# Score tiles of a batch's second group computed in its first group, items of the scans at equal distances

## The diff under test

The 16 score tiles of group 1 of batches 1 to 3 (and their maxima's turn, negation and transfer) leave the end stretch; they are made in steps 2 to 6 of the same batch's group 0 (batch 0 already made its own in its group 0, in steps 1 to 6). The tables of slots are new: eight items of a body begin 4 to 6 slots apart, with the same pattern of parts (only the first part, the front, differs here and there), the first of a body starts 6 slots ahead of it instead of 3, and the last ends in the fourth slot of the end stretch instead of the second slot of the next body. One slot's turned inputs are asked for ahead of the first body, where the new table for batch 0 needs it.

```diff
@@ -63,11 +63,12 @@
 
 FIRST_ITEMS = 6
 BEFORE = [(-4, -3, -1, 0, 1, 1, 2, 2, 3, 4, 3, 4, 5)] * FIRST_ITEMS
-WITHIN = [(-3, -3, -2, -1, 0, 0, 1, 1, 1, 2, 2, 3, 4), (1, 2, 3, 4, 5, 5, 6, 6, 5, 7, 8, 9, 10),
-          (5, 7, 8, 9, 10, 10, 11, 11, 10, 12, 13, 14, 15), (10, 12, 13, 14, 15, 16, 17, 17, 16, 18, 19, 20, 21),
-          (15, 16, 17, 17, 18, 20, 21, 21, 20, 22, 24, 25, 26), (22, 22, 24, 24, 25, 25, 26, 26, 25, 27, 28, 29, 30),
-          (27, 28, 29, 30, 31, 32, 33, 33, 32, 34, 34, 35, 36), (34, 34, 36, 36, 37, 37, 38, 38, 37, 39, 39, 40, 41)]
-AT_LAST = [(-3, -3, -2, -1, 0, 0, 1, 1, 1, 2, 2, 3, 4), (22, 23, 24, 25, 26, 26, 27, 27, 28, 29, 30, 31, 33)]
+WITHIN = [(-6, -5, -4, -3, -2, -2, -1, -1, -1, 0, 0, 1, 2), (0, 0, 1, 2, 3, 3, 4, 4, 4, 5, 5, 6, 7),
+          (4, 5, 6, 7, 8, 8, 9, 9, 9, 10, 10, 11, 12), (9, 10, 11, 12, 13, 13, 14, 14, 14, 15, 15, 16, 17),
+          (13, 14, 15, 16, 17, 17, 18, 18, 18, 19, 19, 20, 21), (17, 18, 19, 20, 21, 21, 22, 22, 22, 23, 23, 24, 25),
+          (22, 23, 24, 25, 26, 26, 27, 27, 27, 28, 28, 29, 30), (28, 28, 29, 30, 31, 31, 32, 32, 32, 33, 33, 34, 35)]
+AT_FIRST = [(-3, -3, -2, -1, 0, 0, 1, 1, 1, 2, 2, 3, 4)] + WITHIN[1:]
+AT_LAST = [WITHIN[0], (22, 23, 24, 25, 26, 26, 27, 27, 28, 29, 30, 31, 33)]
 
 
 def slot_of(b, s):
@@ -81,7 +82,7 @@
         kinds += [(1, b), (0, b + 2) if b + 2 < B else (1, b + 1)]
     plans = [[4 * n + k for k in row] for n, row in enumerate(BEFORE)]
     for b in range(B):
-        plans += [[slot_of(b, k) for k in row] for row in (WITHIN if b < B - 1 else AT_LAST)]
+        plans += [[slot_of(b, k) for k in row] for row in (AT_LAST if b == B - 1 else WITHIN if b else AT_FIRST)]
     plans[0][:2] = plans[1][:2] = (-1, -1)
     items, n_x = [], 0
     for n, row in enumerate(plans):
@@ -125,7 +126,7 @@
     first, last = 2, STEPS - 2
     if b == g == 0:
         first = 1
-    elif g == 0 or (b == B - 1 and g == G - 1):
+    elif b == B - 1 and g == G - 1:
         return []
     if not first <= step <= last:
         return []
@@ -136,7 +137,7 @@
 
 def turned_ahead(b, g):
 
-    return (g > 0 or b == 0) and (b < B - 1 or g < G - 1)
+    return b < B - 1 or g < G - 1
 
 
 def splats_at(b, g):
@@ -207,6 +208,7 @@
     scores(0, 0, range(SM_N))
     slot(23)
     uses.append(("maxima", 0))
+    slot(slot_of(0, 0))
     for b in range(B):
         for g in range(G):
             for step in range(STEPS):
@@ -226,8 +228,6 @@
         for k in range(4):
             slot(slot_of(b, S_ALL + k))
         if b < B - 1:
-            scores(b, G + 1, range(SM_N))
-            uses.append(("maxima", b * G + G + 1))
             uses += [("keys", b + 1), ("kv", b + 1), ("kv_sums", b + 1)]
         for k in range(4, ENDING):
             slot(slot_of(b, S_ALL + k))
@@ -501,7 +501,6 @@
                     slot_passed(k)
                 if ahead:
                     load_res(b + 1, 0)
-                    move_max(b, G + 1)
                 for k in ends[5:]:
                     slot_passed(k)
 
@@ -825,15 +824,8 @@
                 for k in range(4):
                     turn_inputs(slot_of(b, S_ALL + k))
                 if ahead:
-                    def next_tile(n):
-
-                        i = n - NT * NT // 2
-                        if 0 <= i < SM_N:
-                            score_tile(b, G + 1, i)
-
-                    project_out(b, next_tile)
-                    project_v(b + 1, 1, lambda n: next_tile(NT * NT + n))
-                    turn_maxima(b, G + 1)
+                    project_out(b)
+                    project_v(b + 1, 1)
                     turn_keys(b + 1)
                     splat_values(b + 1)
                 else:
@@ -901,6 +893,7 @@
             project_v(0, 0, first_tiles)
             turn_inputs(23)
             turn_maxima(0, 0)
+            turn_inputs(slot_of(0, 0))
             pe.wait_ge(spare_read, 2)
             for b in range(B):
                 body(b)
@@ -1516,19 +1509,8 @@
                     slot_passed(ends[2])
                     affinities(b + 1, 1)
                     splat_sums(b + 1)
-                    tiles = list(range(SM_N))
-
-                    def tile():
-                        row_max(b, G + 1, tiles.pop(0))
-
-                    tile()
-                    slot_passed(ends[3], tile)
-                    while len(tiles) > SM_N // 2:
-                        tile()
-                    slot_passed(ends[4], tile)
-                    while tiles:
-                        tile()
-                    negate_max(b, G + 1)
+                    slot_passed(ends[3])
+                    slot_passed(ends[4])
                 else:
                     for k in ends[1:5]:
                         slot_passed(k)
```

## The computation

```python
h1 = bi_wkv(r=x, k=fside, v=fside, w1, u1, cond)          # two first-order scans each way, over tokens
q, k, v = heads(h1 @ Wq), heads(h1 @ Wk), heads(h1 @ Wv)
scores = einsum('bhqd,bhkd->bhqk', q, k) / sqrt(32)
std = (softmax(scores) @ v) @ Wo                        # 16 heads, 512 x 512 scores each
# a second, weak attention term over 8 "splats" per head is blended in
x1 = x + blend(std, splat_term)
h2 = bi_wkv(r=x1, k=fside, v=fside, w2, u2, cond)      # sigmoid(r) * num / den
out = x1 + h2 @ (sign(ffn_weight) * alpha).T + bias
```

## Where the time went without the edit

| | |
|---|---|
| time, median of 3 | 809.43 us (806.23 to 812.16) |
| time of the profiled execution | 809.21 us |
| its span | 807.5 us |
| TensorE busy | 681.7 us (84%) |
| VectorE busy | 590.4 us (73%) |
| ScalarE busy | 424.8 us (53%) |
| GpSimd busy | 91.0 us (11%) |
| mean granted TensorE clock | 0.952 of full |

### Its profile

One profiled execution on the slowest core, in us unless ns is written; L12 is line 12 of the kernel. 1 busy time (PEld: TensorE's weight loads), 2 busy tenths in 40 slices (PEclk: granted clock), 3 DMA queues, 4 the chain that ended last, 5 costly groups with the idle time before them and its releaser, 6 DMA issues. The chain is left out here.

```text
span 807.5 us, 8646 instructions
## 1 busy us (share of the span) xinstructions
PE 681.7 (84%) x2970; PEld 295.6 (37%) x2970; DVE 590.4 (73%) x846; ACT 424.8 (53%) x611; POOL 91.0 (11%) x75
## 2 busy tenths in 40 slices
PE   2448869888988988889998997799998997899996
PEld 1224433233333345333333344333333354333344
DVE  3878777876857578987867678978858678856623
ACT  4446354545545453774655454765655454544643
POOL 3142111100000020310000020320000010100000
PEclk9979989789989999899999999899999999899999
DMA  9410340204031320240331320240321320133011
GB/s 256 150 52 27 78 117 14 67 26 105 27 79 27 85 73 15 66 103 27 79 98 34 79 78 14 67 104 14 79 68 38 79 65 1 53 79 80 1 40 52
DMA packets 64475, 52.39 MB, mean 65 GB/s; under 512 B 8240, under 2 KB 49456, under 8 KB 64432
## 3 DMA queue, kind: packets, MB, share of 16 engines
q1 hardware_dynamic: 53728, 47.37, 22.8%
q10 hardware_dynamic: 10704, 4.47, 2.2%
HBM read 22.33 MB, written 4.19 MB: 33 GB/s over the span
## 5 line engine op out<-in xcount | busy, mean ns | idle before, releaser
L1429 DVE TENSOR_REDUCE maxima<-scratch 128x1 f32<-128x512 f32 x256 | 169.8, 684 | 78.0 <-PE scratch L684 74.1
L1112 ACT ACTIVATE probs<-unit 128x1024 f32<-128x1024 f32 x128 | 130.3, 1021 | 146.8 <-PE unit L701 131.0
L684 PE MATMUL scratch<-stack 96*128 96x512 f32 x256 | 130.0, 534 | 27.5 <-DVE maxima L1429 21.7
L717 PE MATMUL mix_v<-probs,v_sb 128*32 128x512 f32 x512 | 143.3, 641 | 10.2 <-ACT probs L1112 9.3
L720 PE MATMUL mix_s<-probs,sum_w 128*32 128x512 f32 x512 | 143.3, 641 | 0.0
L560 POOL TENSOR_TENSOR num<-num,kt_sb 128x512 f32<-128x512 f32 x32 | 51.0, 1594 | 606.1 <-DVE num L1292 606.1
L701 PE MATMUL unit<-stack 97*128 97x512 f32 x256 | 104.6, 494 | 7.5 <-ACT v_sb L1052 4.7
L684 PEld LDWEIGHTS scratch<-stack 96*128 96x128 f32 x256 | 48.2, 190 | 132.0 <-DVE maxima L1429 74.7
L701 PEld LDWEIGHTS unit<-stack 97*128 97x128 f32 x256 | 45.3, 199 | 69.3 <-issue 50.9
L633 PE MATMUL unit<-wv_sb,h_all 128*128 128x512 f32 x128 | 66.0, 614 | 0.0
L621 PE MATMUL unit<-h_all,wq_sb 128*128 128x512 f32 x104 | 58.3, 643 | 4.5 <-DVE ratio L1383 2.4
(11 more groups left out here) (191 smaller groups left out, 1010.7 us busy)
## 6 DMA issues: line engine op xcount, KB each, us to landing
stack<-parts SPq DMA_DIRECT2D x192, 128.0 KB, 2.4
f_in<-in_fside_BxSxS SPq DMA_DIRECT2D x32, 256.0 KB, 3.0
x_in<-in_x SPq DMA_DIRECT2D x16, 256.0 KB, 3.9
x_res<-in_x SPq DMA_DIRECT2D x16, 256.0 KB, 2.9
out<-x ACTq DMA_DIRECT2D x16, 256.0 KB, 2.4
wq_sb<-in_L_attn_Wq SPq DMA_DIRECT2D x1, 1024.0 KB, 6.2
wk_sb<-in_L_attn_Wk SPq DMA_DIRECT2D x1, 1024.0 KB, 8.2
ratio<-in_L_ffn_weight SPq DMA_DIRECT2D x1, 1024.0 KB, 9.3
```

Of the source, the lines that this page charges most:

```text
L684: nc.tensor.matmul(dst[:], head[:, 0, P * t:P * t + P], head[:, 1, :], start=True, stop=True).then_inc(full, 1)
L717: nc.tensor.matmul(mix_v[64 * pr + D * j:64 * pr + D * j + D, :], v_sb[:, t, D * h:D * h + D], probs[:, slot(g, s), j, :], start=(t == 0), ...
L1112: nc.scalar.activation(probs[:, slot(g, s)], use.mem[:], ACT.Exp, scale=SCALE).then_inc(use.free, 1)
L1429: nc.vector.tensor_reduce(maxima[:, g % 2, i:i + 1], use.mem[:], AX.X, ALU.max).then_inc(use.free, 1)
```

## Measured

Run time went up by 3.1%.

The kernel after takes 837.51 us (median of 4 runs, 833.66 to 839.75) against 810.79 us before in the same comparison: ratio 1.0313, 95% interval 1.0263 to 1.0363. The profiled execution took 838.26 us with a span of 836.5 us, 29.0 us more than before.

A forecast was written before the change was run, and what follows sets the result against it. The prediction took TensorE, with gaps, to bound the end stretch and VectorE to bound group 0 after the change. End -8 us and group 0 +5 gave -3 a batch, -9 over three: 801 us, range 788 to 813.

The forecast's parts named there:

- The end stretch gives back 8 us a batch: End stretch of the first three batches: tiles 3 us, waits for maxima 3, earlier gating 2, together -8 us.
- One reading in it: End stretch: two projection products between two tiles take 0.94 of 1.10 us, so a tile costs about 0.2 us.
- Group 0 pays 5 us: Group 0 of the next batch: 32 us of VectorE work in a 27 us stretch, so VectorE bounds it, +5 us.
- 3 us off group 0 for an item that would end earlier: Group 0: the item that spilled over into it, about 3 us of VectorE, now ends in the end stretch.
- Even spacing counted as nothing: Groups 1 to 3: evenly spaced items cost nothing, since these groups keep as many of them.
- The way to the other side: Group 0 pays 11 to 12 us against 8 saved, group 1 held up: about 819 us; slower by over 1%: chance 0.14.

## Review

### Why the prediction was wrong

The prediction was 801 us (788 to 813) and "faster" as its likeliest outcome; the kernel came out at 837.5 us, 3.1% slower.

(Group 0 is a batch's first eight steps, the end its last stretch; score tiles and turned inputs share two PSUM banks, the scratch banks, which VectorE and ScalarE empty.)

The main cause is that the receiving stretch had no room. With the tiles moved alone the kernel took 829.25 us against 812.24 (+17.0 us): group 0 of batches 1 to 3 paid 13.1, 13.8 and 9.0 us for tiles whose leaving made the ends 6.7, 7.2 and 4.2 us shorter. The new tables lose beside it: alone they took 824.57 us (+12.3 us).

**The end stretch gives back 8 us a batch: it held in size.** The 16 tiles leave an end stretch in which TensorE was the limit, and the ends came out 7.9, 6.4 and 6.7 us shorter. (Two of the three next batches start 2.1 us later after it, behind inputs that the new tables have turned ahead of their first score matmul.) One reading in it was wrong without harm: what stands between two tiles is one projection matmul in two records, not two matmuls; the cost left over for a tile, some 0.2 us, is the same.

**Group 0 pays 5 us: this step failed.** It was sized by adding VectorE's busy times (24.1 us, plus 10.9 of reductions, less 3 of an item) and taking their sum, 32 us, for the group's length. With the tiles moved alone VectorE was busy 32.06 us in group 0 of batch 1, but the group took 36.3 us, 13.1 more than before; in the whole change it was busy 26.4 us and the group took 34.9 us. That 32 was met is luck: the 24.1 us were read over 27 us, 4.6 us into the next group, while group 0 alone took 23.2 us with VectorE busy 21.6, and the 32.06 still hold the item that the sum had taken off. A sum of busy times is the least that the stretch can take, and here it was short of the time by 4.2 and 8.5 us. The reductions stand in VectorE's queue between scans, the tiles in TensorE's queue between steps, and two banks link them: TensorE waited 4.1 us for maxima and VectorE 4.3 us for tiles in the same group, each behind other work in its own order. Beside these waits TensorE's clock fell: 17 us at 1.2 GHz in that group instead of 7. That VectorE's time in these reductions is a large part of the cost was shown by shortening them alone from 683 to 218 ns: group 0 of batches 1 and 2 fell from 34.9 and 34.6 to 28.5 and 26.5 us, and the granted clock came back from 0.76 and 0.75 to 0.88 and 1.00. Without the tiles, with the new tables alone, the two groups took 20.5 and 22.9 us, so this accounts for 6.4 of 14.4 us and 8.1 of 11.8; how the rest divides among the tiles on TensorE, the order of the queues and the clock was not shown.

The clock is a smaller cause beside it. The same instructions of group 0 of batch 3 took 22.8 us at the full clock, and 25.7 and 25.1 us in two other kernels with about 7 us at the lower one, so 0.43 and 0.33 us for each. Group 2 of batch 1, with the same items and tiles, took 38.4 us at 1.00 with the new tables alone, 40.1 us at 0.96 in three variants of the kernel after and 41.8 us at 0.92 in the kernel after itself; that is some 3 and 7 us at the lower one, so about 0.5 us for each. The Trainium skill ("TensorE: Matmul & The Clock Gate", Terms) puts the penalty at the throttled time times the share of pulses held back, so half of the time at half clock; the 0.33 to 0.5 measured agree roughly. By the measured values (an estimate) the 10 us more at the lower clock in group 0 of batch 1 are worth 3 to 5 of its 11.7 us.

**The prediction also took 3 us off group 0 for an item that would end earlier.** The work did leave, 32.06 to 26.41 us of VectorE busy in batch 1, but with the tiles in place the group got only 1.4 us shorter for it (36.3 to 34.9), and 3.0 in batch 2 (37.6 to 34.6): where an engine waits on order, its busy time can fall without the stretch falling as much.

**Even spacing counted as nothing: this step failed too.** The argument was that groups 1 to 3 keep as many items as before. They do not in group 2: the new tables draw the items forward, out of the end stretch and group 0. Counted in the tables, two items instead of one begin in group 2's slots, which hold 25 of a body's 104 parts instead of 19; in the trace of batch 1 TensorE turns three inputs there instead of one, and VectorE's busy time in groups 1, 2 and 3 rose by 2.0, 5.9 and 0.8 us (25.7 to 27.7, 25.7 to 31.6, 22.9 to 23.7). Group 1 took that without loss, group 2 did not: it took 41.8 us instead of 33.7, and over four batches group 2 lost nearly 18 us. There, by the new table, the seventh item's inputs, two tiles in batches 0 and 1, are also turned into both scratch banks in the middle of group 2's last score tiles, and ScalarE empties them late. With that turning (the item's front) one slot later, behind the tiles, the kernel took 829.86 us, about 7 us less by the ratios to before, and group 2 of batch 1 fell from 41.8 to 36.9 us. Of these 4.9 us the front's place is worth 1.5 by itself, since with the new tables alone the group had the same waits and took 38.4 us at the full clock; the rest goes with the clock (0.92 against 1.00). This is the part of the tables' cost that a run accounts for. The 3 us of group 2 that remain in batch 1, the 5 us in batch 0 (VectorE busy 36.3 us instead of 28.7), and the 3 us of group 3 of batch 0 stand beside the added work; that it is their cause was not shown.

**The way to the other side** named as strongest, the 10.9 us of reductions coming on top whole for about 819 us, was nearly what group 0 did in batches 1 and 2 (+11.7 and +10.8 us; +3.2 in batch 3). The rest of that rival did not happen: group 1 was not held up (33.4 to 33.1 us).

### What to carry to other kernels

Before moving work from one stretch to another, ask of the receiving stretch which engines hand each other results through few buffers, and where in each queue the new work stands; adding busy times gives a lower bound, and here a stretch in which two engines were busy 86 and 93% had no room for it. When a schedule table is made regular, count the parts that fall into each stretch (here 25 instead of 19 in group 2), and check what each entry shares (here two scratch banks) with the work around its new slot. And when a stretch starts to wait on TensorE's partner, count the clock in: the Trainium skill ("Perfetto Trace Analysis", Matmul Optimizations) asks for matmuls back to back because the engine's power follows its use, and the 0.76 granted in group 0 against 1.00 in group 1 agrees. It is not the whole account: with the new tables alone group 0 of batch 1 kept 1.00 with TensorE busy 15.8 of 20.4 us.

### What the runs showed of the hardware

An fp32 matmul of 512 columns leaves two records 0.43 us apart at the full clock (96 records for 48 added matmuls): counts of matmul records are not counts of matmuls. A score tile, whose operands the kernel declares as F32R, leaves one (256 records for 256 tiles).

Seven microseconds of added matmuls that compute nothing made two groups 2 us shorter (34.9 and 34.6 to 32.9 us), with the granted clock at 1.00 instead of 0.76. Fourteen made them 3 us longer.

The granted clock can differ between executions of the same instructions: group 0 of batch 3 had 1.00 in one kernel and 0.87 in another that differs only elsewhere, and took 2.9 us longer with the lower clock.
